# The last normalisation of the feed-forward output: ScalarE pass replaced by an in-place VectorE pass

### Which function is being tuned?

```python
def _layernorm(x, axis=-1, eps=1e-5):
    m = jnp.mean(x, axis=axis, keepdims=True)
    v = jnp.var(x, axis=axis, keepdims=True)
    return (x - m) / jnp.sqrt(v + eps)
...
x = x + _layernorm(_L0_attn_ref(_layernorm(x, axis=-1), ...), axis=-1)
x = x + _layernorm(_L0_ffn_ref(_layernorm(x, axis=-1), L0_ffn_w1, L0_ffn_b1, L0_ffn_w2, L0_ffn_b2), axis=-1)
return x
```

### What does the change do?

The ScalarE activation that wrote `(x * scale + bias)` of one 128x1024 tile to a scratch region `LNT` becomes a VectorE `tensor_scalar` with the same two per-partition scalars, read from SBUF, which writes over the tile in place. The following VectorE addition reads the tile instead of `LNT`, and no longer waits for another engine.

```diff
-                            n4 = p.emit("S", lambda s_, xi2ap=xi2ap: s_.activation(
-                                out=pf(LNT, 1024), in_=xi2ap, func=AF.Identity,
-                                scale=stat(S_R), bias=stat(S_NMR)),
-                                waits=[rtok] + list(state["sqs_guard"]), inc=True)
+                            p.emit("V", lambda v, xi2ap=xi2ap: v.tensor_scalar(
+                                out=xi2ap, in0=xi2ap, scalar1=stat(S_R),
+                                scalar2=stat(S_NMR), op0=ALU.mult, op1=ALU.add),
+                                waits=[rtok])
                             outap = xi2ap
                             ot = p.emit("V", lambda v, s2=s2, outap=outap: v.tensor_tensor(
-                                out=outap, in0=pf(LNT, 1024),
+                                out=outap, in0=outap,
                                 in1=x2b[:, s2 * 1024:(s2 + 1) * 1024], op=ALU.add),
-                                waits=[n4], inc=True)
+                                inc=True)
```

### Where does the old version spend its time?

One profiled execution on the slowest core, in us unless ns is written; L12 is line 12 of the kernel. 1 busy time (PEld: TensorE's weight loads), 2 busy tenths in 40 slices (PEclk: granted clock), 3 DMA queues, 4 the chain that ended last, 5 costly groups with the idle time before them and its releaser, 6 DMA issues.

```text
span 8125.0 us, 85805 instructions; the slowest of 8 cores (8089.3 to 8125.0 us)
## 1 busy us (share of the span) xinstructions
PE 4858.4 (60%) x24576; PEld 2710.5 (33%) x24896; DVE 3379.5 (42%) x6740; ACT 2789.8 (34%) x4193; POOL 1407.1 (17%) x1204
## 2 busy tenths in 40 slices
PE   0075666666656666666647566666665656666665
PEld 0042333333333333333324333333333433333332
DVE  1222444444532444444442244444453234444445
ACT  0032333333332333333333233333333233333333
POOL 1000222222200222222220022222221012222222
PEclk9976666666777766666677666666666766666666
DMA  5500111111121111111120111111112011111111
GB/s 181 188 26 37 52 55 57 56 55 57 52 70 42 45 55 52 52 52 55 55 78 27 37 52 52 52 55 56 57 55 75 19 58 55 55 55 55 54 53 47
DMA packets 124030, 475.62 MB, mean 59 GB/s; under 512 B 14742, under 2 KB 14999, under 8 KB 119467
## 3 DMA queue, kind: packets, MB, share of 16 engines
q1 hardware_dynamic: 100268, 369.44, 14.9%
q0 software_dynamic: 23296, 100.67, 3.4%
HBM read 419.72 MB, written 50.33 MB: 58 GB/s over the span
## 4 chain that ended last, share of the span: by engine, by line
DVE 33%; ACT 25%; PE 23%; issue 10%; DMA 5%; DVEq 2%; POOL 1%; ACTq 1%; SPq 0%; POOLq 0%
DVE poolF L946 6%; ACT poolF L230 4%; ACT poolF L936 4%; ACT poolF L941 4%; DVE poolF L950 3%; DVE poolF L954 3%; ACT poolF L958 3%; ACT poolF L962 3%; DVE poolF L217 3%; DVE poolF L823 2%; DVE poolF L969 2%; DMA poolF<-w_d 2%; PE psA L433 2%; PE psT L261 2%; PE psB L433 2%
## 5 line engine op out<-in xcount | busy, mean ns | idle before, releaser
L261 PE MATMUL psT<-idb,poolB 128*128 128x128 bf16 x1536 | 194.2, 307 | 1824.3 <-ACT poolB L793 773.3
L965 POOL TENSOR_TENSOR poolF<-poolF 128x512 f32<-128x512 f32 x512 | 652.4, 1274 | 2441.1 <-ACT poolF L962 1873.6
L946 DVE TENSOR_SCALAR poolF<-poolF 128x512 f32<-128x512 f32 x512 | 523.2, 1022 | 1294.6 <-ACT poolF L941 1294.6
L958 ACT ACTIVATE poolF<-poolF,cb 128x512 f32<-128x512 f32 x512 | 416.4, 813 | 1223.4 <-DVE poolF L954 1223.0
L261 PEld LDWEIGHTS psT<-idb,poolB 128*128 128x128 bf16 x1536 | 149.7, 139 | 1889.1 <-issue 1889.1
L973 POOL TENSOR_TENSOR poolF<-poolF 128x512 f32<-128x512 f32 x512 | 658.0, 1285 | 74.3 <-POOL poolF L965 1.3
L606 PE MATMUL psG<-lnf,wa 128*128 128x256 bf16 x2048 | 364.3, 339 | 465.4 <-ACT poolB L612 459.7
L925 PE MATMUL psF<-lnf,w1sb 128*128 128x256 bf16 x3584 | 529.3, 312 | 13.8 <-ACT poolF L941 13.8
L843 PE MATMUL psB<-w2b,poolB 128*128 128x512 bf16 x1024 | 480.5, 469 | 90.8 <-DVE poolB L828 73.4
L925 PE MATMUL psE<-lnf,w1sb 128*128 128x256 bf16 x3584 | 507.6, 304 | 1.0 <-ACT poolF L941 0.2
L843 PE MATMUL psC<-w2b,poolB 128*128 128x512 bf16 x1012 | 471.1, 465 | 0.0
(11 more groups left out here) (178 smaller groups left out, 7986.4 us busy)
## 6 DMA issues: line engine op xcount, KB each, us to landing
w2b<-wsc SPq DMA_DIRECT2D x512, 512.0 KB, 3.6
xbuf<-xin SPq DMA_DIRECT2D x48, 512.0 KB, 3.7
xbuf<-xin POOLq DMA_DIRECT2D x48, 512.0 KB, 5.0
yout<-poolF POOLq DMA_DIRECT2D x32, 512.0 KB, 3.0
yout<-poolF SPq DMA_DIRECT2D x32, 512.0 KB, 2.6
poolF<-w_d SPq DMA_DIRECT2D x16, 512.0 KB
poolF<-w_d POOLq DMA_DIRECT2D x16, 512.0 KB, 6.4
poolF<-w_d SPq DMA_DIRECT2D x8, 1024.0 KB
```

What stands on the lines that cost most here:

```text
L261: ttok = p.emit("T", lambda tt, src_slot=src_slot, dc=dc: tt.transpose(psT[:, dc * 128:(dc + 1) * 128], in_=poolB[:, src_slot + dc * 128:s ...
L946: xi4t = p.emit("V", lambda v, SL_A=SL_A, SL_B=SL_B: v.tensor_scalar(out=pf(SL_B, 512), in0=pf(SL_A, 512), scalar1=4.0, scalar2=4.0 * M1, ...
L958: y0t = p.emit("S", lambda s_, SL_E=SL_E, SL_D=SL_D: s_.activation(out=pf(SL_E, 512), in_=pf(SL_D, 512), func=AF.Gelu, scale=cb[:, CB_1:CB ...
L965: dtk = p.emit("G", lambda g_, SL_A=SL_A, SL_F=SL_F, SL_E=SL_E: g_.tensor_tensor(out=pf(SL_A, 512), in0=pf(SL_F, 512), in1=pf(SL_E, 512), ...
```

### How long did it take before?

| | |
|---|---|
| time, median of 2 runs | 8147.83 us (8140.65 to 8155.0) |
| profiled execution, its own time | 8126.52 us |
| span of the slowest core (core 6) in it | 8125.0 us |
| spans of the 8 cores | 8089.3 to 8125.0 us |
| busy on core 6: PE / DVE / ACT / POOL | 60% / 42% / 34% / 17% |
| chain that ended last: DVE / ACT / PE / issue | 33% / 25% / 23% / 10% |
| ACT L1018, 64 times | 1240 ns each |
| DVE L1023, 64 times | 1224 ns each; DVE idle before them 100.5 us in all, ended by ACT L1018 |

### Faster or slower?

New time over old: 0.9966, so close to no change.

| | before | after |
|---|---|---|
| median | 8151.48 us (36 runs) | 8135.46 us (37 runs) |
| ratio after / before, 95% interval | | 0.9966 (0.995 to 0.9981) |
| profiled execution, its own time | 8126.52 us | 8107.07 us |
| span of the slowest core in it | 8125.0 us (core 6) | 8105.6 us (core 4) |
| DVE busy | 3379.5 us | 3431.8 us |

The change made the kernel 0.34% faster: 8151.48 x 0.0034 = 28 us, with 15 to 41 us inside the interval. That is clear of the noise and well under 2%. The ratio is taken over the fast runs and is not the quotient of the two medians, which are only 16 us apart (0.9980); the means of the same runs, 8152.5 and 8125.8 us, are 27 us apart (0.9967).

What follows compares the result with a forecast made beforehand. The prediction took the kernel as latency-bound between groups, by VectorE and ScalarE waiting on each other. Saving 0.65 us (1.72 to 1.07 us) on each of 64 tiles gave 42 us less, hence 8107 us, range 8080 to 8142 us.

Steps and rivals of the forecast that it cites:

- That the pass was on the chain that sets the end: Between two groups: ScalarE's scaling pass lies on the latency chain, with the addition and next statistics pass right behind.
- That TensorE had finished its output projection by then: Between two groups: TensorE has finished its output projection by then and waits too.
- That all 64 tiles count, also where one sequence ends and the next begins: Between groups, seams between sequences included: all 64 tiles taken to be on the chain, 42 us or 0.5% in sum.
- That relieving ScalarE is worth nothing: Between two groups: the freed 1.24 us of ScalarE gains nothing, since ScalarE is idle there.
- The size of the gain per tile, 0.65 us: Last small VectorE instruction to addition: 1.72 us becomes 0.27 + 0.80 = 1.07 us, 0.65 us less per tile.
- its two hand-overs: Around the ScalarE pass, between VectorE and ScalarE: removed together with the pass, with no separate size given.
- The strongest rival: New VectorE pass beside GpSimd arithmetic: 2.04 us, each tile loses 0.70 us, about 8193 us; given little weight.
- The other rival: New VectorE pass, milder case: SBUF scalars cost 1.22 us, leaving 0.12 us per tile, about 8140 us; no chance given.

### Why was the prediction right, and where its sum was off?

The main cause of the measured gain: between two groups of tokens, VectorE and ScalarE work through a strictly serial stretch for each of 64 tiles per core, and the change shortened one link of it from 1.72 to 1.18 us. 64 x 0.54 = 35 us; the traces give 34.2 to 34.3 us less in these stretches on nearly every core, and 34.1 us at the least. The whole kernel gained 28 us by its ratio of 0.9966 (15 to 41 us inside the interval). With four further passes put on each tile, 3.15 us more per tile than before the change, the kernel took 192 us longer than before (ratio 1.0236), against 202 us by the tiles alone: what happens in this stretch reaches the end nearly one to one.

- **That the pass was on the chain that sets the end.** Right. The prediction read it from the chain of waits, where the ScalarE pass, the addition and the next reduction follow each other. The whole-kernel shares (VectorE busy 42%, ScalarE 34%) could not have told it: VectorE got busier by 52 us (3379.5 to 3431.8 us) and the kernel faster.
- **That TensorE had finished its output projection by then.** Not so, but it did no harm. When the ScalarE pass started at 2877.25 us, TensorE was in the second of the projection's four banks, and the fourth came behind it (the trace before, core 6):

```profile
2875.96 2.27 PE L758 MATMUL psB<-wa,poolB 128*128 128x512 bf16 x8
2882.89 2.27 PE L758 MATMUL psD<-wa,poolB 128*128 128x512 bf16 x8
2887.40 0.69 DVE L217 TENSOR_REDUCE poolF<-psA 128x1 f32<-128x512 f32 x1
```

  The step behind the tail needs only the first bank (`psA`), whose last multiplication ended at 2876.02 us, 11 us before the reduction that reads it. In all 28 groups of a core that are followed by another of the same sequence, on all 8 cores, that reduction starts 0.10 us after the tail's last addition, before and after the change. So VectorE and not TensorE sets its start.
- **That all 64 tiles count, also where one sequence ends and the next begins.** Right within what can be measured: with four further passes on each tile 194 us came through of 202 us, on cores with little clock disturbance, and the stretches between one sequence's last tail and the next tail gave none of it back.
- **That relieving ScalarE is worth nothing.** Right. With a useless ScalarE pass of 1.24 us put back beside the new one, ScalarE's busy time was that of before (2789.9 us), and the kernel took 8087.1 us against 8139.61 us, ratio 0.9938; the gain did not go.
- **The size of the gain per tile, 0.65 us.** This is the term of the sum that was off. The prediction took the new VectorE pass at 0.69 us, the duration of a pass of the same size with a constant, and measured was 0.812 us. With constants in place of the scalars read from SBUF it took 0.694 us, so reading two scalars costs 0.12 us. The sum was therefore 42 us where 34 us was there.
- **What the gain is made of.** The prediction spoke of the pass and its two hand-overs as one. With the pass on VectorE but 1.23 us long, the stretch was 1.59 us and the ratio 0.9993 (0.9975 to 1.0012). So three quarters of the gain (0.41 of 0.54 us per tile) is the faster pass. The two hand-overs of before (0.31 us from L253 to the pass, and 0.17 us from its end to the addition) gave way to two steps inside VectorE (0.26 and 0.11 us), and that leaves only about 0.1 us.
- **The strongest rival,** a VectorE pass slowed by GpSimd arithmetic, did not come about: all 64 passes took 811 to 815 ns, and GpSimd had been without work for 49.33 us when the store of the first tile was issued.
- **The other rival,** that scalars read from SBUF would cost the faster rate altogether (1.22 us), was wrong in kind: the cost is 0.12 us on top of the fast pass.
- **The time, 8107 us.** The measured 8135.46 us lies inside the range of 8080 to 8142 us, but 28 us above the point. Of these, 8 us are the pass that was taken too short. The kernel before was itself slower by 4 us over 36 runs than in the two that were known. The remaining 16 us are not explained: the two medians are only 16 us apart where the tails are 34 us shorter, and single runs after lie between 8075.53 and 8162.92 us. So that the median fell inside the range is in part luck. It lies nearer to the 8140 us of the milder rival than to the forecast; what decides between them is the pass of 812 ns, not the median.

The two rates agree with the Trainium skill. The Trainium skill, "VectorE: DVE Perf Modes", section "The perf-mode tier table", says that a float32 `tensor_scalar` with operands in SBUF processes two elements per cycle where a float32 `tensor_tensor` is held to one. Here the same 128x1024 tile took 0.69 us in the one and 1.23 us in the other. The Trainium skill, "ScalarE: Activation LUTs", section "What ACT_TABLE_LOAD costs", gives an activation 186 ns plus 0.833 ns per element and about 93 ns for each scale or bias read per partition. Worked out from that page as an estimate, 186 + 853 + 186 = 1225 ns; the rows show 1240 ns.

### What carries over to other kernels?

Where a latency-bound stretch alternates between engines, give each pass to the engine that does this shape fastest, and count how often the stretch runs: 0.54 us was worth 34 us here because it occurs 64 times, and busy shares say nothing of it. Price a new pass from a row with the same kind of operands too, since scalars read from SBUF are not free. To find out whether a stretch is on the chain, add a known amount of work to it: four extra passes gave a signal of 192 us where the change itself gave 28 us.

### What did the runs show of the hardware?

- A VectorE `tensor_scalar` of 128x1024 float32 in SBUF took 694 ns with two constants, and 812 ns with two scalars read per partition. A `tensor_tensor` of that size took 1.23 us, a ScalarE activation with scale and bias per partition 1.24 us.
- A hand-over from VectorE to ScalarE and back took 0.48 us in all (0.31 and 0.17), two steps within VectorE 0.37 us (0.26 and 0.11): the pair of hand-overs cost only about 0.1 us more.
- The `tensor_scalar` passes wrote over the tile that they read: 0.69 us with constants, 0.81 us with scalars from SBUF.
- Beside GpSimd arithmetic a VectorE `tensor_scalar` was slower. In the trace before, core 6, 424 of the 512 passes of 128x512 at L946 overlap a GpSimd `tensor_tensor` and average 1145 ns; the 88 that do not average 427 ns.
- Spans were longer where the granted TensorE clock was lower, even in this kernel, whose TensorE is busy for 60% of the span: the kernel before averaged 8106.6 us on cores at 0.750 or more, and 8130.1 us on cores under 0.740.
